# Score products further ahead, norms interleaved with products, and two streams of scatters in a four-layer graph network

**Profile.** One profiled execution on the slowest core, in us unless ns is written; L12 is line 12 of the kernel. 1 busy time (PEld: TensorE's weight loads), 2 busy tenths in 40 slices (PEclk: granted clock), 3 DMA queues, 4 the chain that ended last, 5 costly groups with the idle time before them and its releaser, 6 DMA issues. The chain is left out here.

```text
span 1422.0 us, 19818 instructions
## 1 busy us (share of the span) xinstructions
PE 1306.8 (92%) x8064; PEld 732.4 (52%) x8064; DVE 851.2 (60%) x1417; ACT 518.2 (36%) x882; POOL 536.5 (38%) x244
## 2 busy tenths in 40 slices
PE   5999979999999679998999999959998999999998
PEld 3656753332323255554444444545445777767775
DVE  6898867878787794003412243371117878888885
ACT  5117863434344340011001211161015656665664
POOL 0000000455555455563455553545204444444443
PEclk9999999999999979999999999979999999999999
DMA  7579999211100311102211113111708687787740
GB/s 209 193 236 328 328 333 323 41 3 2 2 3 2 87 14 2 3 2 89 61 3 2 2 2 105 3 3 2 189 33 203 135 183 170 178 183 175 176 106 23
DMA packets 103925, 147.07 MB, mean 103 GB/s; under 512 B 72985, under 2 KB 73615, under 8 KB 101297
## 3 DMA queue, kind: packets, MB, share of 16 engines
q1 hardware_dynamic: 32911, 144.35, 36.9%
q0 software_dynamic: 70720, 1.06, 5.0%
q10 hardware_dynamic: 195, 0.27, 0.1%
HBM read 86.24 MB, written 59.05 MB: 102 GB/s over the span
## 5 line engine op out<-in xcount | busy, mean ns | idle before, releaser
L654 POOL DMA_INDIRECT edge_weights<-mem x170 | 362.4, 2132 | 616.9 <-DMA edge_weights<-mem 616.7
L400 PE MATMUL ps<-mem 128*128 128x417 f32 (+2 forms) x816 | 319.5, 551 | 7.8 <-ACT mem L1437 2.6
L1562 POOL TENSOR_TENSOR mem<-mem 125x1250 f32<-125x1250 f32 x40 | 148.7, 3718 | 253.0 <-ACT mem L1654 253.0
L400 PEld LDWEIGHTS ps<-mem 128*128 128x128 f32 (+1 forms) x816 | 157.1, 194 | 156.7 <-issue 150.3
L469 PE MATMUL ps<-mem 125*128 125x417 bf16 (+1 forms) x1080 | 206.5, 353 | 7.0 <-ACT mem L206 2.1
L469 PEld LDWEIGHTS ps<-mem 125*128 125x128 bf16 x1080 | 105.8, 98 | 107.7 <-issue 12.8
L1654 ACT ACTIVATE mem<-mem 125x1250 f32<-125x1250 f32 x80 | 108.2, 1353 | 127.9 <-DVE mem L1698 127.8
L1698 DVE CUSTOM_DVE_ANT_0 mem<-ps,mem 125x1251 f32<-125x1251 f32 x80 | 113.6, 1458 | 40.8 <-PE ps L1574 33.6
L999 ACT ACTIVATE mem<-ps 125x834 f32<-125x834 f32 (+1 forms) x120 | 98.4, 862 | 100.5 <-PE ps L894 100.5
L1053 DVE TENSOR_TENSOR mem<-mem 125x834 f32<-125x834 f32 (+1 forms) x120 | 123.3, 1028 | 4.1
L894 PE MATMUL ps<-mem 64*125 64x417 f32 (+1 forms) x480 | 104.2, 546 | 11.4 <-issue 6.8
(11 more groups left out here) (161 smaller groups left out, 1295.8 us busy)
## 6 DMA issues: line engine op xcount, KB each, us to landing
edge_weights<-mem SPq DMA_DIRECT2D x12, 4072.0 KB, 44.2
mem<-edge_weights SPq DMA_DIRECT2D x10, 4375.0 KB
mem<-edge_keys_row SPq DMA_DIRECT2D x10, 1062.5 KB, 5.6
mem<-edge_weights SPq DMA_DIRECT2D x10, 507.8 KB
mem<-in_x SPq DMA_DIRECT2D x10, 448.0 KB
edge_masks<-mem SPq DMA_DIRECT2D x10, 305.2 KB
mem<-edge_masks SPq DMA_DIRECT2D x10, 273.4 KB
edge_weights<-mem POOLq DMA_INDIRECT x170, 3.6
```

What stands on the lines that cost most here:

```text
L400: last = nc.tensor.matmul(bank(u)[:, 0:right.shape[-1]], left, right, start=(j == 0), stop=(j == len(pairs) - 1))
L654: pool.indirect_dma_start(table, bass.IndirectOffsetOnAxis(ap=widx[:, t:t + 1], axis=0), wsum[:, t, :], None, compute_op=ALU.add).then_inc ...
L1562: nc.gpsimd.tensor_tensor(p, p, weights[i % 2][:, :, 2 * pr + 1], ALU.mult).then_inc(s_wp, 1)
```

**Timings so far.**

- median of three runs: 1427.82 us
- the profiled execution: 1423.87 us, span 1422.0 us
- granted TensorE clock, mean: 0.974
- TensorE busy: 1306.8 us (92%)
- VectorE busy: 851.2 us (60%)
- ScalarE busy: 518.2 us (36%)
- GpSimd busy: 536.5 us (38%)

**Task.**

```python
h = relu(layernorm(x))
# L0: q, k, v = h @ W; score = exp(clip(k[src].q[dst] / 8, -5, 5)), 8 heads of 64
#     h + segment_sum(v[src] * score) / (segment_sum(score) + 1e-6), then batch norm
x = x + L0(h);  h = relu(layernorm(x))
# L1: mean(h over incoming edges) @ Wl.T + h @ Wr.T + b, relu, and the same again
x = x + L1(h);  h = relu(layernorm(x))
# L2: xw = h @ W.T; segment_sum(dinv[row] * dinv[col] * xw[row]) + b; batch norm; gelu; + h
x = x + L2(h);  h = relu(layernorm(x))
# L3: logits = q[rows].k[cols] / 8 + edge_attr; softmax over the edges of a row; @ v[cols]; @ Wo + bo
x = x + L3(h)
```

**Modification.** In the first attention TensorE issues scores two pairs of blocks ahead instead of one; the small operations on denominators stand at other steps. In three norm stages TensorE does products between the turns: the first pass of the gather over group 0 (`beside`), the product with the convolution's weights (`follow`), and the values of the last attention (`follow`); the banks of these stages go from four to two for each use. The scatters all stand ahead of the attention on GpSimd and alternate between two halves of the table; each waits only for the one before it in its own half, unless an edge lies outside the bands. The edge masks use two buffers instead of three and no longer wait for the bias sums. Diagonal counts are added ahead of the second norm. In the last attention the mask is loaded ahead of the weights, and the output is stored ahead of both.

```diff
...
-            def vector(dve):
+            def vector(dve, follow=None):
                 def inverse(i, part):
...
                         inverse(i - 1, 1)
+                    if follow and i >= ahead + 3:
+                        follow(dve, i - ahead - 3)
                 inverse(NB - 1, 0)
                 inverse(NB - 1, 1)
+                if follow:
+                    for i in range(NB - ahead - 3, NB):
+                        follow(dve, i)
...
-            def tensor(pe):
+            def tensor(pe, follow=None, beside=None):
                 def turn(i):
...
                     last.then_inc(turned, 1)
-                for i in range(NB + ahead):
+                for i in range(NB + ahead + 2):
                     if i < NB and produce:
                         produce(pe, i)
-                    if i >= ahead:
+                    if ahead <= i < NB + ahead:
                         turn(i - ahead)
+                        if beside:
+                            beside(pe, i - ahead)
+                    if follow and i >= ahead + 2:
+                        pe.wait_ge(stored, past + i - ahead - 1)
+                        follow(pe, i - ahead - 2)
...
-            def pe_(pe, many, packed=None):
+            def block_of_first_pass(pe, i):
+                for u in groups[0]:
+                    m, c0, cn = MC[u]
+                    nc.tensor.matmul(ps[:, u % 8, 0:cn], upper(source[:, i, m * 128:(m + 1) * 128]),
+                                     upper(counts[:, i, c0:c0 + cn]), start=(i == 0), stop=False)
+
+            def pe_(pe, many, packed=None, begun=False):
                 def run(count_parts):
...
                         for n, (part, cpart) in enumerate(passes):
+                            if begun and g == 0 and n == 0:
+                                continue
                             if g == 0 and part and cpart is upper:
...
                     store("d", u, ps[:, u % 8, :]).then_inc(done, 1)
-            return pe_, dve_, ready, done
+            return pe_, dve_, ready, done, block_of_first_pass
...
-        s_scat = sem("weights_scattered")
-
-        def scatter(pool, first, last):
-
-            for t in range(first, last):
-                if t == 0:
-                    pool.wait_ge(s_fill, 16 * FILL_DMAS)
-                    pool.wait_ge(s_wsum, BATCHES)
-                    pool.wait_ge(e0, 4)
-                else:
-                    pool.wait_ge(s_scat, 16 * t)
+        s_scat = [sem(f"weights_scattered{j}") for j in range(2)]
+        STREAM = TILES // 2
+
+        def scatter(pool, in_bands):
+
+            for n in range(TILES):
+                k, stream = divmod(n, 2)
+                t = stream * STREAM + k
+                if k:
+                    pool.wait_ge(s_scat[stream], 16 * k)
+                if not in_bands and n:
+                    pool.wait_ge(s_scat[1 - stream], 16 * (k + stream))
                 pool.indirect_dma_start(table, bass.IndirectOffsetOnAxis(ap=widx[:, t:t + 1], axis=0), wsum[:, t, :],
-                                        None, compute_op=ALU.add).then_inc(s_scat, 16)
+                                        None, compute_op=ALU.add).then_inc(s_scat[stream], 16)
...
-        EARLY_SCATTERS = 90
-
         def count_gpsimd(pool):
-            scatter(pool, 0, EARLY_SCATTERS)
+            pool.wait_ge(s_outside, 5)
+            found = pool.value_load(outside)
+            pool.wait_ge(s_fill, 16 * FILL_DMAS)
+            pool.wait_ge(s_wsum, BATCHES)
+            pool.wait_ge(e0, 4)
+            with pool.If(found < 1):
+                scatter(pool, True)
+            with pool.Else():
+                scatter(pool, False)
...
             pe.wait_ge(qkv0[3]["a"], 34)
-            scores(0)
-            scores(1)
+            for it in range(4):
+                scores(it)
             pe.wait_ge(s_cev, 4)
...
                     continue
-                for n in (it + 1, it + 2):
+                for n in (it + 3, it + 4):
                     if n < len(steps0):
...
                                      ps[0:B, 2 * (it % 2):2 * (it % 2) + 2, 0:cn], ACT.Exp, scale=SCALE).then_inc(s_exp0, 1)
-                if g == 0 and i in (1, 3, 5):
-                    store_degrees(act, (1, 3, 5).index(i), False)
-                if g >= 1 and i == 3:
+                if g == 0 and i in (3, 5, 7):
+                    store_degrees(act, (3, 5, 7).index(i), False)
+                if g >= 2 and i == 1:
+                    store_spread(g - 2)
+                if g >= 1 and i == 5:
                     store_denominators(g - 1)
-                if g >= 1 and i == 5:
+                if g >= 1 and i == 9:
                     widen(g - 1)
-                if g >= 1 and i == 8:
-                    store_spread(g - 1)
+            store_spread(len(groups0) - 2)
             store_denominators(len(groups0) - 1)
...
                 nc.vector.tensor_tensor(p, p, many_heads, ALU.mult).then_inc(s_mask, 1)
-                if g == 0 and i == 7:
+                if g == 0 and i == 9:
                     dve.wait_ge(s_degc, 3)
...
                     nc.vector.tensor_copy(many, most).then_inc(s_most, 1)
-                if g >= 1 and i == 4:
+                if g >= 1 and i == 5:
                     invert(g - 1)
-                if g >= 1 and i == 8 and g + 1 < len(groups0):
+                if g >= 1 and i == 9 and g + 1 < len(groups0):
                     normalise(g - 1)
...
-        def turned_block(source):
+        def turned_block(source, banks=4, first=0):
...
                 def produce(pe, i):
-                    if i >= 4:
-                        pe.wait_ge(emptied, i - 3)
+                    if i >= banks:
+                        pe.wait_ge(emptied, i - banks + 1)
                     for k in range(KT):
-                        last = nc.tensor.transpose(ps[0:B, i % 4, k * 128:(k + 1) * 128],
+                        last = nc.tensor.transpose(ps[0:B, first + i % banks, k * 128:(k + 1) * 128],
                                                    source[:, k, i * B:(i + 1) * B], ident)
...
-        def add_bank(ready, emptied, dest, other, reloaded=False):
+        def add_bank(ready, emptied, dest, other, reloaded=False, banks=4, first=0):
...
                 dve.wait_ge(ready, i + 1)
-                nc.vector.tensor_tensor(dest[:, i, :], ps[0:B, i % 4, :], other[:, i, :], ALU.add).then_inc(emptied, 1)
+                nc.vector.tensor_tensor(dest[:, i, :], ps[0:B, first + i % banks, :], other[:, i, :], ALU.add).then_inc(emptied, 1)
                 dve.wait_ge(emptied, i + 1)
...
         ln1_v, ln1_s, ln1_pe, ln1_done, h1_turned = norm_and_turn(
-            "ln1", xn, hn, add_bank(s_x1p, s_x1, xn, xld, reloaded=True), turned_block(aT)(s_x1p, s_x1))
+            "ln1", xn, hn, add_bank(s_x1p, s_x1, xn, xld, reloaded=True, banks=2, first=4),
+            turned_block(aT, banks=2, first=4)(s_x1p, s_x1), turn_banks=(6, 2))
         rest1 = [vn[:, i, :] for i in range(NB)]
...
                 nc.gpsimd.tensor_tensor(xn[:, i, :], xn[:, i, :], b2B, ALU.add).then_inc(s_b2add, 1)
-            scatter(pool, EARLY_SCATTERS, TILES)
...
             pe.wait_ge(s_bn0d, KT - 1)
-            ln1_pe(pe)
+            ln1_pe(pe, beside=g1[4])
             pe.wait_ge(s_x1, NB)
...
             found = pe.value_load(many[0:1, :], min_val=0, max_val=EDGES)
-            g1[0](pe, found, s_pack)
+            g1[0](pe, found, s_pack, begun=True)
...
         edge_masks = nc.dram_tensor("edge_masks", (N, N), BF16, kind="Internal").ap()
-        made_masks = [view(Mem.turned + j * N // 2, N // 2, p=B).bitcast(BF16) for j in range(3)]
-        s_mmade, s_msaved = sem("mask_made"), [sem(f"mask_saved{j}") for j in range(3)]
+        made_masks = [view(Mem.turned + j * N // 2, N // 2, p=B).bitcast(BF16) for j in range(2)]
+        s_mmade, s_msaved = sem("mask_made"), [sem(f"mask_saved{j}") for j in range(2)]
         def z1_sync(sp):
...
                 sp.wait_ge(s_mmade, i + 1)
-                sp.dma_start(edge_masks[i * B:(i + 1) * B, :], made_masks[i % 3]).then_inc(s_msaved[i % 3], 16)
-            for j in range(3):
-                sp.wait_ge(s_msaved[j], 16 * len(range(j, NB, 3)))
+                sp.dma_start(edge_masks[i * B:(i + 1) * B, :], made_masks[i % 2]).then_inc(s_msaved[i % 2], 16)
+            for q in s_msaved:
+                sp.wait_ge(q, 16 * NB // 2)
...
             dve.wait_ge(s_fill, 16 * FILL_DMAS)
-            dve.wait_ge(s_b2add, NB)
             for i in range(NB):
-                if i >= 3:
-                    dve.wait_ge(s_msaved[i % 3], 16 * (i // 3))
-                nc.vector.tensor_scalar(made_masks[i % 3], counts[:, i, :], 0.0, EMPTY, ALU.is_le, ALU.mult).then_inc(s_mmade, 1)
+                if i >= 2:
+                    dve.wait_ge(s_msaved[i % 2], 16 * (i // 2))
+                nc.vector.tensor_scalar(made_masks[i % 2], counts[:, i, :], 0.0, EMPTY, ALU.is_le, ALU.mult).then_inc(s_mmade, 1)
...
```

(93 more changed lines are left out.)

**Predicted.** The prediction took TensorE, busy 92% of the span, to bound the kernel, leaving only its idle time and low-clock time to win. Its terms, 11+7+7+9-1 = 33 us, gave 1395 us, range 1382 to 1412.

**Outcome.** The edit saved 5.0% of the run time.

The kernel took 1357.21 us (median of four runs, 1352.91 to 1357.48) against 1427.37 us for the kernel before beside it. The ratio is 0.9504, with a 95% interval of 0.9481 to 0.9526: 70 us faster. The forecast was 1395 us with a range of 1382 to 1412.

A forecast was written before the change was run, and what follows sets the result against it.

The forecast's parts named there:

- 7, 7 and 9 us: Norm stages after first attention, in second SAGE layer, before last attention: independent work fills TensorE's waits, saving 7, 7, 9 us.
- 1 us lost by the scatters: Two scatter streams on GpSimd: 1 us gained by an earlier load for the last attention, perhaps 2 us lost by VectorE's clip.
- nothing on TensorE waited for them, so it brings 1 us: GpSimd's scatters: no TensorE work waited for them, so two streams bring only 1 us, by an earlier last-attention load.
- a slower clip of VectorE: Two scatter streams: VectorE's clip slows beside a busier GpSimd, costing perhaps 2 us.
- two streams would nearly halve the 616.9 us: GpSimd's scatters: two streams nearly halve the 616.9 us of idle time in which each waits for the one before.
- All twelve should go: -11 us: First attention: nearly all twelve TensorE waits for masked probabilities, 13.1 us, go with scores two pairs ahead: -11 us.
- some 15 us of the 27.3 us: Opening norm, unchanged: holds some 15 us of TensorE's 27.3 us that include the waits for ScalarE's norm (L226).
- The two-bank rings: Attention and norms: with denser scatters they make VectorE and the norm chain the limit, 1436 us; slower kernel given 0.03.

**Why the prediction was wrong.**

The forecast was 1395 us: 11 us from the first attention, 7, 7 and 9 us from three norm stages, and 1 us lost by the scatters. The kernel took 1357.21 us. The direction was right, and each stage that the forecast named got shorter. Its premise, that TensorE alone bounds the kernel, was not, and of its terms one had the wrong sign and size, one was half its size, one was missing, and the three norms together were 5 us too large. Between the two spans, 66.4 us, the stages give 25.3 us in the first attention, 3.7, 7.5 and about 7 in the norm stages, 10.9 in the last attention, and 13 where work waited behind the scatters, less 1.4 us ahead of the first weighted sum.

**The main cause, and the step that failed: "nothing on TensorE waited for them, so it brings 1 us".** The forecast said this of the scatters, and took off 2 us for a slower clip of VectorE. But GpSimd's single stream of 170 dependent scatters was a second limit of the kernel, as long as TensorE's own work beside it. It began at 250.7 us, and its last scatter was issued at 991.2 us. Behind it stood, in GpSimd's program, the sum of x and the output bias (from 992.4 us), then the saving of x to memory (the ten transfers were issued from 996.6 us on, behind 4.4 MB of weights and a mask), and then the first store of a query, which waits until x is saved (1040.9 us). ScalarE and VectorE waited for this saving, and TensorE for ScalarE, between 1030 and 1100 us of the kernel before:

```profile
ACT mem L1437 <- DMA x_saved<-mem: 49.6, 1, 49.6
...
DVE mem L1438 <- DMA x_saved<-mem: 12.4, 1, 12.4
...
PE ps L400 <- ACT mem L1437: 2.6, 1, 2.6
```

TensorE's own wait there was 2.6 us: the two chains met within a few microseconds. Hence a shorter chain of TensorE alone bought nothing. With scores two pairs ahead alone, the first attention was 25 us shorter and the kernel 0.03% faster (0.9971 to 1.0022): TensorE stood 31.3 us at an earlier reader of the same chain, told below. With the norm interleavings alone the ratio was 0.9991, with 14.6 us of waiting there and 17.0 us at the queries; with masks that no longer wait for the bias sums, alone, it was 1.0011, with 21.2 us at the queries. And with the whole change but the second stream, TensorE stood idle for 79.8 us before the queries, and the kernel was 1.1% instead of 5.0% faster. The second stream is thus worth 17 us alone and, by the ratios of two chips, 56 us in company: it is what lets the others reach the end. With two streams, scores two pairs ahead shortened the span by 24.8 us; with one they brought nothing.

The waits list misled, not by its numbers but by how it was read. It says what TensorE waited for, and while both chains end together, TensorE waits for almost nothing that belongs to the other. The row on the scatters had the answer, though it was misread too: of its 616.9 us of waiting, 247.4 us are the one wait before the first scatter, and some 370 us waits for the scatter before. With 362.4 us busy that is 732 us, about half the span in one dependent chain, with a reader at its end. (That two streams would nearly halve the 616.9 us came true as a number, 330.8 us, by luck: the waits between scatters fell to 86 us, a quarter.) "Waited for nothing" should have been checked by asking when the last scatter ends and what is issued behind it.

**An earlier toll of the same chain.** The scatters also delayed the bias sums to 631.5 us, and through them the masks to 642.9 to 667 us and VectorE's copies of z1 behind them. In the run with scores two pairs ahead alone TensorE stood 31.3 us for those copies, and its 24 us were gone. The stretch ahead of the first x2 product (the second gather) is 8.8 us shorter in the kernel after. Either cure works: masks that don't wait for the sums, alone, brought that product forward by 10.6 us, two streams alone shortened the stretch by 8.7 us. In the kernel after the bias sums come at 689.8 us, and the masks, made from 563.4 us on, don't mind.

**"All twelve should go: -11 us" was the right mechanism at half its size.** The stage became 25.3 us shorter. TensorE's idle time was 17.9 us of the stage; the other 7.4 us were inside its busy time (256.66 us for 1524 matmuls before, 249.30 us for 1516 after), whose ends are modelled. About 1.4 us of it only moved ahead of the first weighted sum, with the eight matmuls. The forecast counted TensorE's twelve named waits; the weight loads waited 46.3 us for masked probabilities, in 54 waits:

```profile
PEld ps L908 <- DVE mem L1053: 46.3, 54, 2.9
```

After, the same kind of wait is 13.6 us over 29. The pace shows it as well: 226 matmuls in 40 us before, 246 after. The lookahead is what pays; the later steps of the small operations alone shortened the stage by 2.2 us.

**The norm stages: 7, 7 and 9 us forecast.** They measured 3.7, 7.5 and about 7 us (11.6 us less the 4.5 us that two streams alone bring in the same stretch). With the interleavings alone the second gave 7.6 us, so that term is right, but the first gave 0.7 us. The first stage as one stretch (length, busy time of PE, PEld, DVE, ACT and POOL, granted clock), before and after:

```profile
486.30:598.10 111.80, 93.50 (x487) 53.14 (x484) 59.18 (x103) 20.84 (x39) 56.61 (x26) 0.91 0.18 33
```

```profile
462.40:570.50 108.10, 89.13 (x487) 50.88 (x484) 60.95 (x105) 21.10 (x39) 84.04 (x41) 0.95 0.27 38
```

TensorE's idle time, 18 to 19 us, did not shrink there; the 3.7 us are in its busy time, with a granted clock of 0.95 instead of 0.91. TensorE's work moved forward but VectorE's splits did not: the first of them (L442, L452 after) began 29.7 us behind the last weighted sum before and 33.3 us after. The forecast named this and took too little off; that the splits alone account for the missing 3 us isn't shown. The forecast's reading that some 15 us of the 27.3 us stand at the opening norm was too high, it was 12.2 us; no term hangs on it.

**Missing: the order of the transfers in the last attention.** The forecast gave it no term. The stage became 10.9 us shorter. Mask and output ahead of the weights, alone, made the kernel 9 us faster (ratio 0.9936) and the stage 13.3 us shorter, because VectorE had waited 19.3 us in seven waits for rows of x queued behind 4.4 MB of weights.

**The cost of a busier GpSimd was right and harmless.** VectorE's clip went from 645 to 676 ns (means from 260 to 480 us before and to 460 us after), some 0.03 us per step, and VectorE had the room: it was 87% busy from 300 to 340 us. The multiplication by counts stayed at 1028 and 1027 ns. The Trainium skill, page "GPSIMD Engine Reference", section "8. Key points", says that GpSimd shares its SBUF interfaces with VectorE and contends with it in a two-port mode or with two SBUF inputs. In this trace the clip, with one input, slowed by 31 ns, and the mode it ran in isn't shown; the multiplication, which has two inputs from SBUF, shows no slowing, so for it the trace does not agree.

The two-bank rings, feared as the way to a slower kernel, cost nothing that shows: in the kernel after no stage is longer than before but for 1.4 us ahead of the first weighted sum, where four scores are issued instead of two.

**What to carry to other kernels.**

Look for long chains of dependent small transfers and follow their end: a chain that keeps its own engine busy half of the time can be as long as the busiest engine's work, and the waits list of that engine won't name it. When parts of a change bring nothing one by one although their stages get shorter, look for where they all lose it: in each of these runs a wait behind the same chain grew. And put what is needed first ahead of a large transfer on the same queue, even when the large one is needed soon as well.

**What the runs showed of the hardware.**

A scatter of 125 rows of 32 bytes took 3.6 us from issue to landing and kept GpSimd busy for about 2.0 us (medians). One dependent stream took 4.4 us for each (80 of them from about 643 to 991 us) and two streams 2.6 us (170 in 440 us), near GpSimd's own mean of 2.1 us. The Trainium skill, page "DMA: Bandwidth & Descriptors", section "Anatomy of one DMA — SWDGE (gpsimd) path", puts a fixed cost of about 2.0 us on a transfer that GpSimd issues, most of it the receipt of the write. By that figure, as an estimate, a landing would come 1.6 us sooner than the 3.6 us of these traces, whose scatters also add to what is in memory; the measurement decides.

Idle time costs the clock as well: in the 60 us in which TensorE did nothing the granted clock fell to 0.50, and it was 0.58 in the 10 us that followed.

The end of a single stream varied between executions and chips: its last scatter was issued between 991 and 1001 us in the profiled runs of the kernel before and of it with one part of the change other than the second stream, and at 1018 us in the kernel after with one stream, on a chip where the first one started 16 us later. The kernel before had medians from 1427 to 1451 us, the highest on that chip, where the kernel with two streams and scores two pairs ahead took 1390.7 us, no more than expected from the other chips (1389). That what hangs on such a chain takes over its spread fits these numbers; no run was made to show it.
